# Context scores of a fused layer: chunks of ctx merged on ScalarE and VectorE ahead of TensorE

**Trace summary.** The page is one execution under the profiler, slowest core; times in us unless marked ns, Lnnn a source line. Parts: engine busy times, 40 slices in busy tenths (PEclk is TensorE's granted clock), DMA queues, the critical chain, the costliest instruction groups (busy, mean ns, idle before and its releaser), DMA issues.

```text
span 627.1 us, 14261 instructions
## 1 busy us (share of the span) xinstructions
PE 552.2 (88%) x3703; PEld 287.5 (46%) x3758; DVE 478.9 (76%) x1473; ACT 344.4 (55%) x671; POOL 415.9 (66%) x404
## 2 busy tenths in 40 slices
PE   4602565999999999999999999999999999999993
PEld 2301232545454555454545554555555455555551
DVE  2367983887888888888878787888887978786661
ACT  1168562555555555555465565555555666666640
POOL 2363655767777777777777777777777777757331
PEclk9955577999999999999999999999999999999997
DMA  8999994788979798979797879886827364533110
GB/s 310 426 345 356 397 360 142 201 299 212 324 201 327 204 306 223 326 212 316 205 324 204 314 208 305 233 274 196 269 68 185 92 189 160 170 119 119 65 78 2
DMA packets 63721, 145.27 MB, mean 232 GB/s; under 512 B 32796, under 2 KB 33180, under 8 KB 55968
## 3 DMA queue, kind: packets, MB, share of 16 engines
q0 software_dynamic: 25776, 67.54, 34.1%
q10 hardware_dynamic: 12672, 58.72, 28.4%
q1 hardware_dynamic: 25200, 18.11, 9.4%
HBM read 112.42 MB, written 35.83 MB: 236 GB/s over the span
## 4 chain that ended last, share of the span: by engine, by line
PE 74%; DMA 9%; issue 4%; POOL 4%; DVE 3%; SPq 2%; ACT 2%; ACTq 1%; POOLq 0%
PE ps_mm L762 52%; PE ps_lnT L741 9%; DMA w_all<-in_w_T 5%; PE ps_e L638 4%; PE ps_x L670 3%; DMA xb<-in_x,meta 3%; PE ps_bcast L733 2%; POOL queue L462 2%; DVE w_all L878 2%; PE ps_rows L724 1%; ACT w_all L533 1%; SPq L416 1%; DMA queue<-payload,entry 1%; POOL out L481 1%; POOL xb L475 1%
## 5 line engine op out<-in xcount | busy, mean ns | idle before, releaser
L762 PE MATMUL ps_mm<-w_all,hiT 128*128 x1080 | 323.5, 382 | 0.5
L762 PE MATMUL ps_mm<-w_all,loT 128*128 x540 | 205.4, 380 | 0.0
L475 POOL DMA_INDIRECT xb<-in_x,meta x136 | 149.3, 1098 | 68.6 <-issue 31.5
L584 ACT ACTIVATE hiT<-ps_lnT 128x512 f16<-128x512 f32 x135 | 80.6, 597 | 183.7 <-PE ps_lnT L741 183.1
L481 POOL DMA_INDIRECT out<-res,meta x135 | 135.9, 1007 | 63.9 <-issue 35.7
L462 POOL DMA_INDIRECT queue<-payload,entry x128 | 126.9, 992 | 70.3 <-DVE payload L1003 35.6
L1123 DVE SCALAR_TENSOR_TENSOR res<-ps_mm,pick_scale,xb 128x512 f32<-128x512 f32 x135 | 101.3, 751 | 81.7 <-PE ps_mm L762 79.8
L762 PEld LDWEIGHTS ps_mm<-w_all,hiT 128*128 128x128 f16 x1080 | 99.7, 98 | 126.5 <-issue 25.6
L554 ACT ACTIVATE junk<-xb,meta 128x512 bf16<-128x512 f32 x136 | 97.0, 713 | 29.0 <-DMA xb<-in_x,meta 25.1
L576 ACT ACTIVATE ln<-xb,ln_bias,rstd 128x512 f32<-128x512 f32 x135 | 108.4, 803 | 0.0
L1109 DVE SCALAR_TENSOR_TENSOR xb<-xb,delta,ps_bcast 128x512 f32<-128x512 f32 x136 | 100.6, 739 | 9.7 <-PE ps_bcast L733 8.6
(11 more groups left out here) (122 smaller groups left out, 411.7 us busy)
## 6 DMA issues: line engine op xcount, KB each, us to landing
c_in<-in_ctxT ACTq DMA_DIRECT2D x22, 1024.0 KB, 7.3
x_in<-in_xT ACTq DMA_DIRECT2D x22, 1024.0 KB
w_all<-in_w_T SPq DMA_DIRECT2D x8, 1024.0 KB, 30.1
c_in<-in_ctxT_blocks ACTq DMA_DIRECT2D x6, 1024.0 KB, 10.6
x_in<-in_xT_blocks ACTq DMA_DIRECT2D x6, 1024.0 KB
c_in<-in_ctxT SPq DMA_DIRECT2D x3, 1024.0 KB, 5.4
x_in<-in_xT SPq DMA_DIRECT2D x3, 1024.0 KB
meta<-queue SPq DMA_DIRECT2D x136, 3.0 KB
```

The costliest lines, as they stand in the source:

```text
L475: pool.indirect_dma_start(xb[:, n % X_BUFS, :], None, x_rows, bass.IndirectOffsetOnAxis(ap=meta[:, n, 0:1].bitcast(U32), axis=0), bounds_c ...
L584: nc.scalar.activation(hiT[:, n % 2, :], ps_lnT[:, :], ACT.Copy).then_inc(hi_set, 1)
L762: last = nc.tensor.matmul(ps_mm[:, n % 2, :], lhs[:, n % 2, xs], w[:, bass.ds(e, 1), here].rearrange("p a h -> p (a h)"), start=(k == 0), ...
```

**Old kernel.**

| | before |
|---|---|
| time, median of 3 | 634.73 us |
| time of the profiled execution | 628.93 us |
| span in the profile | 627.1 us |
| TensorE busy | 552.2 us (88%) |
| VectorE busy | 478.9 us (76%) |
| ScalarE busy | 344.4 us (55%) |
| GpSimd busy | 415.9 us (66%) |
| matmuls of ctx, L638 | 44.3 us in 496 records |
| granted TensorE clock, mean | 0.951 |

**Task.**

```python
# x, ctx: (32, 512, 512); mlp_weight (1, 1024); gate_w (8, 512); expert_w (8, 512, 512)
w_enc, w_dec = mlp_weight[0][:512], mlp_weight[0][512:]
enc_proj = ctx @ w_enc                                   # (32, 512)
dec_proj = layernorm(x) @ w_dec                          # (32, 512)
x = x + dec_proj[:, :, None] + enc_proj[:, None, :] + mlp_bias[0]

h = layernorm(x)
chosen = argmax(h @ gate_w.T, axis=-1)                   # one expert of 8 per token
x = x + h + expert_w[chosen] applied to h
```

**Patch.** From step 5 on, ScalarE multiplies the first chunk of a half by its column of weights in place, VectorE adds the second chunk times its weights, and TensorE sums the merged chunk over partitions with a matrix of ones. The scaling stands 5 (first half) and 3 (second half) slots ahead of the step, the merge 4 and 2 slots ahead of it. Steps 0 to 4 stay as they were.

```diff
+MERGED_FROM = 5
+SCALED_AT, MERGED_AT = (-5, -3), (-4, -2)
...
+        def merge_at(u, offset):
+
+            s, left = divmod(u - offset, TS)
+            return s if left == 0 and MERGED_FROM <= s < NS else None
...
+            def scale_ctx(s, h):
+                k, turn = input_buffer(2 * s + h)
+                act.wait_ge(c_loaded[k], 16 * turn)
+                nc.scalar.activation(c_in[:, k, 0, :], c_in[:, k, 0, :], ACT.Copy, scale=encw[:, 2 * h, 0:1])\
+                  .then_inc(c_scaled, 1)
...
+                for h in range(2):
+                    s = merge_at(u, SCALED_AT[h])
+                    if s is not None:
+                        scale_ctx(s, h)
                 s = step_at(u, 3)
                 if s is not None:
                     copy_enc_scores(s)
...
+            def score_merged(s, h):
+                if h == 0:
+                    pe.wait_ge(se_copied, s)
+                    pe.wait_ge(enc, at(ENC, s - 1, "now"))
+                k, turn = input_buffer(2 * s + h)
+                pe.wait_ge(c_merged, 2 * (s - MERGED_FROM) + h + 1)
+                for j in range(4):
+                    last = nc.tensor.matmul(ps_e[ROWS * j:ROWS * (j + 1), 0:BLOCK], ones[:, 0:ROWS],
+                                            c_in[:, k, 0, BLOCK * j:BLOCK * (j + 1)], start=(h == 0), stop=(h == 1))
+                last.then_inc(c_scored, 2)
...
                 for c in range(HC):
                     s = step_at(u, c)
-                    if s is not None:
+                    if s is not None and s >= MERGED_FROM:
+                        if c % 2 == 1:
+                            score_merged(s, c // 2)
+                    elif s is not None:
                         score_ctx(s, c)
...
+            def merge_ctx(s, h):
+                k, turn = input_buffer(2 * s + h)
+                dve.wait_ge(c_scaled, 2 * (s - MERGED_FROM) + h + 1)
+                stt(c_in[:, k, 0, :], c_in[:, k, 1, :], encw[:, 2 * h + 1, 0:1], c_in[:, k, 0, :],
+                    ALU.mult, ALU.add).then_inc(c_merged, 1)
...
+                for h in range(2):
+                    s = merge_at(u, MERGED_AT[h])
+                    if s is not None:
+                        merge_ctx(s, h)
```

More of the change, by code:

```diff
@@ L267, in build @@
         w_lo_set = sem("w_lo_set")
+        c_scaled = sem("c_scaled")
+        c_merged = sem("c_merged")
         c_scored = sem("c_scored")
```

**Outcome.** Change in run time: +1.3%.

The change made the kernel slower: 642.08 us (median of 4 runs, 641.20 to 647.05) against 634.42 us before (4 runs). The ratio is 1.0134, with a 95% interval of 1.0094 to 1.0174.

A forecast was written before the change was run, and what follows sets the result against it. The prediction took GpSimd's indirect transfers, 31.2 us a step with half a microsecond of slack, to bound the steady stage, with TensorE also on the path. Its sum was 634.7 - 5.5 + 2 = 631.2 us, range 624 to 637.

The forecast's parts named there:

- faster as the likeliest side: Whole kernel: chance 0.58 of faster, against 0.26 within 0.3% and 0.16 slower.
- GpSimd binds, so TensorE's relief is mostly lost: Steady stage: of TensorE's 13 us over 11 steps, at most 0.5 us a step, 5.5 us, counts as gained.
- GpSimd's 31.2 us a step taken as untouched: Steady stage: 24 transfers at 1.3 us with issue make 31.2 us a step; the change doesn't touch GpSimd's issue time.
- VectorE made late, charged 2 us: Steady stage: a merge delays VectorE's finish, mix and low in the next tile; 0.2 us a step, 2 us in all.
- The rival that the prediction named for the slower side: Steady stage: VectorE delays each step 0.8 us more, GpSimd gives nothing back, near 640 us; slower had chance 0.16.
- Durations of the new instructions: Two merges and two scalings a step, 1024 columns: about 1.2 us each on VectorE, 1.0 us each on ScalarE.

**Why the prediction was wrong.**

The prediction was 631 us, between 624 and 637, with faster as the likeliest side; the kernel took 642.08 us, a ratio of 1.0134.

**The main cause.** Each merge is one VectorE instruction of 1.28 us with two inputs in SBUF, and an indirect transfer that GpSimd starts while it runs doesn't get through until it is over: such a transfer ends 0.84 to 0.92 us after the merge and takes up to 1.70 us in place of about 1.0. There are two merges a step and mostly one transfer in each, so GpSimd needed 25.59 us of transfers a step where it had needed 24.35, and it had only 0.5 us a step to spare. A step went from 32.19 to 33.24 us. With the merge turned into one instruction of 1.21 us with one input, and the scalings and waits in place, no transfer grew and the kernel took 0.9943 of the kernel before; the change, run again beside it, took 1.0146. The difference, 2.0% or 12.7 us of 627.4, is the price of the hold. The traces of these two kernels agree: the transfers that start in the instruction, 22 at 1.64 us with the merge and 20 at 1.00 us with the reduction, differ by some 14 us in all, and GpSimd was busy for 430.4 and 416.7 us. The Trainium skill, "SBUF — State Buffer", section "Who interferes with whom", says that a VectorE instruction with two SBUF inputs contends with a GpSimd instruction that reads SBUF, since its second input comes through the read interface that the two share. By that rule the indirect transfers, whose offsets lie in SBUF, are held by the merge and not by the reduction with one input, and the runs agree on both.

**GpSimd binds, so TensorE's relief is mostly lost: right.** The prediction counted 24 transfers a step at 1.3 us with their issue, about half a microsecond of slack a step, and let only 5.5 of TensorE's 13 us count. The trace before has 0.5 us of idle time a step beyond issue. With TensorE's part of the change done alone, without scalings and merges, the kernel took 0.9924 of the kernel before, a gain of 4.7 us.

**GpSimd's 31.2 us a step taken as untouched: the step that failed.** The prediction took GpSimd's time as fixed because its program wasn't touched, and put what the merges do to it at nothing. It had found the engine that binds and then priced the new VectorE work only against VectorE's and TensorE's own time. The term that was missing, 13 us, is larger than all those that were in the sum, and it has the other sign to their total. The sum with it, 631.2 + 12.7 = 644 us, comes near the 642.08 us measured.

**VectorE made late, charged 2 us: about right, and the wrong worry.** With the one-input instruction and the scalings the kernel is 0.2% (1.2 us) slower than with TensorE's part alone, and the intervals (0.9920 to 0.9966 and 0.9897 to 0.9950, each against its own runs of the kernel before) overlap, so it is a rough size. With each merge cut in four, VectorE was busier than with the change, 29.4 against 28.5 us a step, and the kernel took 0.9983 of the kernel before. The rival that the prediction named for the slower side, VectorE over 90% full at 640 us, would have come close to the time for a reason that these two runs rule out.

**Durations of the new instructions: right in size.** From the split of the weights, instructions of 2048 columns, the prediction had 1.2 us for a merge and 1.0 us for a scaling; they took 1.28 and 1.14 us. The scaling never waited for its load.

**The evidence was there before.** The trace of the kernel before holds the same effect in its opening. VectorE splits the weights with instructions of 2.35 us that have two inputs in SBUF, and the gathers beside them take twice their time. The timeline of the kernel before, 55 to 75 us:

```profile
58.17 1.01 POOL L475 DMA_INDIRECT xb<-in_x,meta  x1 [0.31 <-issue]
...
58.75 9.29 DVE L878 SCALAR_TENSOR_TENSOR w_all<-w_all,w_scale 128x2048 f16<-128x2048 f32 x4
...
59.48 2.49 POOL L475 DMA_INDIRECT xb<-in_x,meta  x1 [0.30 <-issue]
...
62.27 1.96 POOL L475 DMA_INDIRECT xb<-in_x,meta  x1 [0.30 <-issue]
```

In the steady stage most long VectorE instructions of that kernel read one input from PSUM, and the 201 transfers that start in one of them (`res`, `xb` or `loT`) took 1.05 us at most. But `oh`, a tensor_tensor of 0.69 us, reads two inputs from SBUF, and of the 15 transfers that start in it, 14 end 0.84 to 0.92 us after it and take up to 1.49 us; the last one started as it ended. The timeline of the kernel before, 316 to 321 us, has both kinds:

```profile
318.00 0.69 DVE L1100 TENSOR_TENSOR oh<-batch_of_col_b,meta 128x512 bf16<-128x512 bf16 x1
...
318.12 1.48 POOL L475 DMA_INDIRECT xb<-in_x,meta  x1 [0.31 <-issue]
...
319.77 0.75 DVE L1123 SCALAR_TENSOR_TENSOR res<-ps_mm,pick_scale,xb 128x512 f32<-128x512 f32 x1 [1.09 <-PE ps_mm L762]
...
319.90 1.01 POOL L481 DMA_INDIRECT out<-res,meta  x1 [0.30 <-issue]
```

The two transfers start 0.12 and 0.13 us into their instruction. `res` is longer than `oh` and of the same kind as the merge, and yet only the transfer in `oh` grows. So it is two inputs in SBUF that hold a transfer up, and neither the length nor the kind of the instruction. The row that priced the merge, the split of the weights, thus also carried the warning: a price has to be looked up on the neighbours of a row too.

**What to carry to other kernels.**

When an engine that isn't touched is the one that binds, ask of each new instruction what it does to that engine, and look in the trace at what ran beside the same kind of instruction before. Where GpSimd issues indirect transfers back to back, give VectorE instructions with at most one input in SBUF, or cut them short: here cutting one merge of 1024 columns into four took 1.66 us instead of 1.28 us of VectorE and made the kernel 1.6% faster than the uncut one (0.9983 against 1.0146, run in two groups). Work taken off an engine that looks 99% busy can be worth no more than the slack of the next one: here 0.5 us a step or 5.7 us over eleven steps, of which 4.7 us were gained.

**What the runs showed of the hardware.**

- The hold is one-sided in time: the 21 transfers already running when a merge starts take 0.97 to 1.04 us, each of the 22 merges takes 1.28 us, and only a transfer that starts inside a merge grows. Of the 22 such transfers 20 end 0.84 to 0.92 us after the merge, so they take what is left of the merge at their start and these 0.84 to 0.92 us. Three that started within 0.05 us of a merge's start, in two of the traces, kept 0.97 us.
- The hold doesn't bridge instructions: between four merges of 256 columns that follow each other every 0.4 us a transfer gets through, and it takes 1.25 us at most.
- It isn't bound to the merge: `oh`, a tensor_tensor of 0.69 us with two bf16 inputs in SBUF, stretches a transfer to 1.49 us in the kernel before, and 201 transfers in instructions with one input in PSUM take 1.05 us at most.
- A transfer costs GpSimd 0.30 us of issue on top of its 1.0 us, also where it waits for nothing; 24 of them leave 0.5 us of a 32.2 us step, while the profile shows the engine as 66% busy.
